# Two graph-attention layers: one graph's first normalisation on ScalarE, in a new order of steps

## The diff under test

A tuple `SCALAR_NORM` names the graphs, here graph 1 alone, whose layer-0 normalisation goes to ScalarE: the inverse root as exp(-0.5 * ln(var + eps)), and the rows as one activation with scale and shift per tile. VectorE makes the shift, -mean * rstd, in one small operation for all four tiles. GpSimd does nothing for `stats0` of that graph. The list of steps is arranged anew throughout; around the normalisation of graph 1 it is shown below. Elsewhere, the `mask` steps are (0,2,1), (0,3,0), (0,7,0), (1,2,0), (1,3,0), (1,11,0) before, as (graph, quad, pair), and (0,2,0), (1,2,1), (1,3,0), (1,3,1), (1,11,0) after.

```diff
+SCALAR_NORM = (1,)
 # ScalarE
+            def rstd0_of(g):
+                if g in SCALAR_NORM:
+                    act.wait_ge(stats0_ready[g], T)
+                    act.activation(ve0[g][:], mv0[g][:, :, 1], ACT.Ln, bias=eps[:, 0:1]).then_inc(variance0_ready[g], 1)
+                    act.wait_ge(variance0_ready[g], 1)
+                    act.activation(rstd0[g][:], ve0[g][:], ACT.Exp, scale=-0.5).then_inc(rstd0_ready[g], 1)
+
+            def norm0(g):
+                if g in SCALAR_NORM:
+                    act.wait_ge(shift0_ready[g], 1)
+                    for t in range(T):
+                        act.activation(xn[g][:, t, :], X[g][:, t, :], ACT.Identity, bias=shift0[g][:, t:t + 1],
+                                       scale=rstd0[g][:, t:t + 1]).then_inc(xn_ready[g], 1)
...
+                "stats0": rstd0_of, "norm0": norm0, "q1": q1, "k1": k1, "v": values, "scores1": exp1,
 # VectorE
             def norm0(g):
                 dve.wait_ge(rstd0_ready[g], 1)
+                if g in SCALAR_NORM:
+                    dve.scalar_tensor_tensor(out=shift0[g][:], in0=mv0[g][:, :, 0], scalar=-1.0, in1=rstd0[g][:],
+                                             op0=ALU.mult, op1=ALU.mult).then_inc(shift0_ready[g], 1)
+                    return
                 for t in range(T):
                     dve.tensor_scalar(xn[g][:, t, :], X[g][:, t, :], mv0[g][:, t, 0:1], rstd0[g][:, t:t + 1],
                                       ALU.subtract, ALU.mult).then_inc(xn_ready[g], 1)
 # GpSimd
             def rstd0_of(g):
+                if g in SCALAR_NORM:
+                    return
                 pool.wait_ge(stats0_ready[g], T)
 # the list, around the normalisation of graph 1
-    (0, 'max1', 0, 15), (1, 'context0', 3), (1, 'stats0'), (0, 'mrow1', 0), (0, 'q1', 1), (0, 'seed1', 0, 0),
-    (1, 'norm0'), (0, 'v', 0), (0, 'max1', 1, 0), (0, 'max1', 1, 1), (0, 'max1', 1, 2), (0, 'scores1', 0, 0),
-    (1, 'transpose', 0), (1, 'ones_row'), (1, 'transpose', 1), (0, 'v', 1), (0, 'seed1', 0, 1), (0, 'max1', 1, 3),
+    (0, 'max1', 0, 13), (0, 'max1', 0, 14), (0, 'max1', 0, 15), (1, 'context0', 3), (0, 'mrow1', 0), (1, 'stats0'),
+    (0, 'q1', 1), (0, 'v', 0), (1, 'norm0'), (0, 'max1', 1, 0), (0, 'max1', 1, 1), (0, 'max1', 1, 2),
+    (0, 'max1', 1, 3), (0, 'scores1', 0, 0), (1, 'transpose', 0), (1, 'transpose', 1), (0, 'max1', 1, 4),
+    (0, 'v', 1), (0, 'seed1', 0, 1), (1, 'q1', 0), (1, 'v', 0), (0, 'max1', 1, 5), (0, 'max1', 1, 6),
```

More of the change, by code:

```diff
@@ L35 @@
 ORDER = [
-    (0, 'prepare', 'folded'), (0, 'split', 0), (0, 'split', 1), (0, 'q0', 0), (0, 'prepare', 'bias'), (0, 'q0', 1),
[5 rows of a table removed]
-    (1, 'u', 1), (1, 'u', 2), (1, 'u', 3), (0, 'transpose', 0), (0, 'transpose', 1), (1, 'clip'), (1, 'floor'),
[36 rows of a table removed]
-    (0, 'project', 2), (1, 'high_output', 0), (0, 'project', 3), (0, 'stats1', 1), (0, 'stats1', 2),
[3 rows of a table removed]
-    (1, 'denominators1', 8), (1, 'inverse', 1), (1, 'scores1', 9, 0), (1, 'part', 0), (1, 'part', 1),
-    (1, 'ahead', 0), (1, 'low', 0), (1, 'low', 1), (1, 'scores1', 10, 0), (1, 'ahead', 1), (1, 'project', 0),
@@ L85 @@
[L85 to L89, removed]
@@ L90 @@
-    (1, 'centre', 2), (1, 'centre', 3), (1, 'finish', 2), (1, 'finish', 3), (1, 'project', 3),
+    (0, 'prepare', 'folded'), (0, 'split', 0), (0, 'split', 1), (0, 'prepare', 'bias'), (0, 'q0', 0), (0, 'q0', 1),
[5 rows of a table added]
+    (1, 'u', 1), (1, 'u', 2), (1, 'u', 3), (0, 'transpose', 0), (0, 'transpose', 1), (0, 'ones_row'), (1, 'clip'),
[30 rows of a table added]
+    (1, 'mask', 2, 1), (0, 'inverse', 1), (1, 'mask', 3, 0), (1, 'scores1', 2, 0), (1, 'denominators1', 0),
[4 rows of a table added]
+    (1, 'inverse', 0), (0, 'project', 1), (1, 'scores1', 7, 0), (1, 'seed1', 8, 0), (0, 'project', 2),
[5 rows of a table added]
@@ new lines @@
+    (1, 'part', 1), (1, 'ahead', 0), (1, 'low', 0), (1, 'low', 1), (1, 'scores1', 10, 0), (1, 'ahead', 1),
+    (1, 'scores1', 11, 0), (0, 'norm1', 3), (1, 'stats1', 0), (1, 'stats1', 1), (1, 'inverse', 2),
+    (1, 'mask', 11, 0), (1, 'project', 0), (1, 'project', 1), (1, 'centre', 0), (1, 'finish', 0), (1, 'centre', 1),
+    (1, 'part', 2), (1, 'values1', 8), (1, 'values1', 9), (1, 'denominators1', 9), (1, 'part', 3),
+    (1, 'values1', 10), (1, 'denominators1', 10), (1, 'denominators1', 11), (1, 'values1', 11), (1, 'low', 2),
@@ L91 @@
+    (1, 'low', 3), (1, 'finish', 1), (1, 'ahead', 2), (1, 'ahead', 3), (1, 'project', 2), (1, 'stats1', 2),
+    (1, 'stats1', 3), (1, 'centre', 2), (1, 'centre', 3), (0, 'output', 1), (1, 'finish', 2), (1, 'finish', 3),
+    (1, 'project', 3),
 ]
@@ L253, in two_layer_graph_attention @@
         ve0, rstd0 = sb_each("ve0", [P, T]), sb_each("rstd0", [P, T])
+        shift0 = sb_each("shift0", [P, T])
         mx1 = sb_each("mx1", [P, GROUPS, PER_GROUP, T])
@@ L323, in two_layer_graph_attention @@
         rstd0_ready = sem_each("rstd0_ready")
+        shift0_ready = sem_each("shift0_ready")
         xn_ready = sem_each("xn_ready")
@@ L955, in _ @@
                 "prepare": prepare, "split": split, "q0": q0, "u": context_rows, "floor": floor,
-                "exp0": exp0, "turn0": weights_turned, "transpose": rows_transposed, "q1": q1, "k1": k1, "v": values, "scores1": exp1,
+                "exp0": exp0, "turn0": weights_turned, "transpose": rows_transposed,
+                "stats0": rstd0_of, "norm0": norm0, "q1": q1, "k1": k1, "v": values, "scores1": exp1,
                 "log": log_adjacency, "seed1": seed1,
```

## What the kernel has to compute

```python
# layer 0
scores = einsum('bod,bid->boi', x @ Wq, x @ Wk) / sqrt(256)
attn = where(adj == 0, 0, softmax(where(adj == 0, -1e18, scores)))
y = x + einsum('boi,bie->boe', attn, x) @ Wc
x = (y - mean(y)) * rsqrt(var(y) + 1e-5) * gamma + beta      # rows of 256 channels
# layer 1, per head
logits = q @ k.T / sqrt(32) + log(clip(adj, 1e-8))
out = softmax(logits) @ v
x = layer_norm(x + concat(out) @ Wo.T)
```

## Where the time went without the edit

| | before |
|---|---|
| time, median of 3 runs | 162.68 us (162.26 to 162.91) |
| profiled execution: its time, span of its slowest core | 162.06 us, 160.3 us |
| spans of the 8 cores | 159.2 to 160.3 us |
| TensorE busy | 149.0 us (93%) |
| VectorE busy | 112.0 us (70%) |
| ScalarE busy | 95.5 us (60%) |
| GpSimd busy | 79.7 us (50%) |
| chain that ended last | PE 78%, DVE 9%, ACT 8%, issue 2% |

### Profiler output for the unedited kernel

One profiled execution on the slowest core, in us unless ns is written; L12 is line 12 of the kernel. 1 busy time (PEld: TensorE's weight loads), 2 busy tenths in 40 slices (PEclk: granted clock), 3 DMA queues, 4 the chain that ended last, 5 costly groups with the idle time before them and its releaser, 6 DMA issues.

```text
span 160.3 us, 2648 instructions; the slowest of 8 cores (159.2 to 160.3 us)
## 1 busy us (share of the span) xinstructions
PE 149.0 (93%) x932; PEld 92.5 (58%) x932; DVE 112.0 (70%) x238; ACT 95.5 (60%) x184; POOL 79.7 (50%) x87
## 2 busy tenths in 40 slices
PE   5999998999999889998799999999999999999870
PEld 1678877889787466576574355233323234859450
DVE  2146944698377999877769797868997341769873
ACT  3045538506845406069757797897997678967330
POOL 1000820923006804930019699979992370798930
PEclk9999999999999999999999999999999999999996
DMA  4799995000002841514306712660000000001032
GB/s 136 194 278 343 211 322 191 2 0 4 4 0 65 225 105 31 137 41 108 86 0 155 215 31 50 166 177 4 4 0 0 2 4 2 0 4 42 24 119 80
DMA packets 10045, 14.27 MB, mean 89 GB/s; under 512 B 2096, under 2 KB 6064, under 8 KB 10032
## 3 DMA queue, kind: packets, MB, share of 16 engines
q1 hardware_dynamic: 8496, 10.96, 24.0%
q0 software_dynamic: 1536, 3.15, 7.7%
HBM read 6.69 MB, written 1.05 MB: 48 GB/s over the span
## 4 chain that ended last, share of the span: by engine, by line
PE 78%; DVE 9%; ACT 8%; issue 2%; DVEq 0%; POOL 0%; POOLq 0%; ACTq 0%
PE scores L702 11%; PE misc L572 9%; PE misc L625 8%; PE denominators L737 7%; PE values L737 7%; PE misc L670 5%; PE misc L591 4%; PE misc L605 4%; PE scores L697 3%; PE misc L763 3%; PE scores L507 3%; PE values L728 2%; PE denominators L728 2%; PE misc L658 2%; ACT XNH L868 2%
## 5 line engine op out<-in xcount | busy, mean ns | idle before, releaser
L1083 DVE TENSOR_REDUCE mx<-misc 128x1 f32<-128x512 f32 x64 | 40.2, 681 | 4.7 <-PE misc L670 4.7
L436 POOL DMA_DIRECT2D KS<-K1H x32 | 16.1, 507 | 30.9 <-DVE K1L L1025 30.9
L1227 POOL TENSOR_TENSOR PR<-PR,ADJ 128x1024 f32<-128x1024 f32 x10 | 23.7, 2385 | 14.5 <-ACT PR L891 9.3
L891 ACT ACTIVATE PR<-scores 128x512 f32<-128x512 f32 x48 | 26.1, 596 | 8.0 <-PE scores L702 7.6
L702 PE MATMUL scores<-QS,KS 97*128 97x512 f32 x48 | 19.2, 463 | 0.0
L702 PEld LDWEIGHTS scores<-QS,KS 97*128 97x128 f32 x48 | 8.0, 187 | 15.6 <-ACT PR L891 7.8
L625 PE MATMUL misc<-U,P 128*128 128x257 f32 x64 | 15.2, 385 | 0.6 <-DVE X L1062 0.5
L670 PE MATMUL misc<-K1H,Q1H 32*128 32x512 f32 x64 | 13.1, 494 | 1.2 <-ACT ROWS L854 0.6
L914 ACT ACTIVATE scores<-ADJ 128x512 f32<-128x512 f32 x24 | 13.6, 612 | 0.0
L625 PEld LDWEIGHTS misc<-U,P 128*128 128x128 f32 x64 | 11.7, 189 | 3.1 <-issue 1.6
L1096 DVE TENSOR_TENSOR PR<-PR,ADJ 128x1024 f32<-128x1024 f32 x6 | 10.9, 1812 | 3.5 <-ACT PR L891 2.9
(11 more groups left out here) (172 smaller groups left out, 319.6 us busy)
## 6 DMA issues: line engine op xcount, KB each, us to landing
ADJ<-adj_t SPq DMA_DIRECT2D x2, 1024.0 KB, 12.3
KS<-K1H POOLq DMA_DIRECT2D x32, 64.0 KB, 2.3
QS<-Q1H SPq DMA_DIRECT2D x32, 64.0 KB, 2.2
P<-x_t SPq DMA_DIRECT2D x4, 256.0 KB, 7.7
X<-x SPq DMA_DIRECT2D x2, 512.0 KB, 13.9
KS<-K1L POOLq DMA_DIRECT2D x16, 64.0 KB, 2.3
QS<-Q1L SPq DMA_DIRECT2D x16, 64.0 KB, 2.4
out<-X SPq DMA_DIRECT2D x4, 256.0 KB, 2.4
```

Source lines behind the costliest of these rows:

```text
L436: queue.dma_start(stack[row:row + DK, PER_GROUP * group + h, :].bitcast(F32), src[part, group, :].bitcast(F32)).then_inc(loaded[g][group], ...
L891: act.activation(PR[quad % WEIGHT_BUFFERS][:, h, :], ST[n][:], ACT.Exp, scale=SCALE1).then_inc(exp_done, 1)
L1083: dve.tensor_reduce(mx1[g][:, group, h, t:t + 1], misc_bank(g, "max1", group, n)[:], AX.X, ALU.max, negate=True).then_inc(misc_drained["dv ...
L1227: pool.tensor_tensor(w, w, clipped, ALU.mult).then_inc(masked_pool, 1)
```

## Timing with the edit

Change in run time: +3.5%.

The kernel after takes 168.47 us (168.10 to 168.64) against 162.8 us beside it: a ratio of 1.0349, 95% interval 1.0316 to 1.0383. It is slower by about 5.7 us; 161.8 us was forecast.

What follows compares the result with a forecast made beforehand. TensorE was taken to bound most of the kernel, with about 2 us of idle time to win. About 1.1 us back from VectorE less some 0.2 for ScalarE gave -0.9: 162.7 to 161.8 us, range 160.3 to 163.5.

Steps and rivals of the forecast that it cites:

- the forecast's sum: Whole kernel: about 1.1 us back from VectorE, some 0.2 us taken by ScalarE; -0.9 us, 162.7 to 161.8 us.
- TensorE starves near graph 1's rows: TensorE idles 0.73 us from 55 to 62 and 1.34 us from 72 to 80; about 2 us could be won.
- The mask that goes from VectorE to GpSimd: One 1.81 us mask product moves to GpSimd where TensorE is full and weight buffers give slack; VectorE's list has five, not six.
- The chain from statistics to rows: Graph 1's normalisation: about as long, the power saved matched by two small operations, a hand-over, a query's high part, a values copy.
- The four row operations: Graph 1's rows: leave VectorE (1.37 us together) for ScalarE, at about 0.38 us each, as copies of 258 columns.
- the power's 1.04 us: Graph 1's normalisation: GpSimd's power, 1.04 us, leaves the chain.
- VectorE's relief: Near graph 1's rows: of VectorE's 1.37 us, about 1.1 us was to come back as earlier drained banks.
- The other side: ScalarE delays layer 1's first exponentials and transposed rows' split by 2.1 us, about 1 hidden: 163.8 us; over 0.5% slower: 0.22.
- ScalarE's added load: In ScalarE's fullest stretch, the added work takes back some 0.2 us of the gain.

## Afterwards

### Why the prediction was wrong

The main cause of the slower kernel is one place in the new list, far from the normalisation. A subtraction of VectorE with two inputs in SBUF (a low output part, 128 x 512) came up while GpSimd ran four masks and a residual without a pause. It took 4.58 us, against 1.07 in the kernel before and 0.68 where GpSimd is silent. Behind it stood the last four reductions of graph 1's maxima, where before there was one; TensorE waited 2.49 us for them and then worked at half clock for 3.4 us on seven cores, 6.8 us on the slowest. What the fall of the clock cost can be read against a core on which it did not fall: in the kernel with the new list and the old normalisation, core 1 had a gap of 2.69 us and kept its clock, and the same TensorE work behind the gap took 5.16 us there, about 6.7 us with 3.4 us at half clock, and 8.21 us on the slowest core of the change. So the fall cost some 1.5 us on seven cores and 3.05 us on the slowest, where 2.49 and 3.05 are 5.5 of the 6.0 us by which the longest span grew (160.3 to 166.3).

Two runs show the cause from both ends: with that one step moved behind the four reductions the kernel took 163.94 us (ratio to before 1.0080, against 1.0349 for the change), and with GpSimd's four masks left out (a part of the computation) and the step in its place it took 163.17 us (1.0055), the subtraction 0.68 us. With the new list and the old normalisation it took 167.49 us (1.0287), so that the list makes most of the loss.

The second cause is the move to ScalarE itself. Alone, on the old list, it made the kernel 0.9% slower (164.22 us); and with the subtraction moved, putting the normalisation back on GpSimd and VectorE brought the ratio from 1.0080 down to 1.0016 (162.44 us). So it costs 1.0 to 1.4 us, where the forecast's sum had a gain of 0.9 us.

Point by point:

- *TensorE starves near graph 1's rows, and the matrix work stays the same, so that idle time is all there is to win.* This bounds what could be won. It said nothing of what could be lost: a new gap, and a lower clock after it, in a stretch where TensorE had been fully busy.
- *The mask that goes from VectorE to GpSimd does no harm, since TensorE is full there and the weight buffers give slack.* This is the step that failed, and with it the rest of the new list, which the sum put at nothing. It looked at one mask in total and at the weights, where graph 0 alone gave GpSimd seven masks in place of five, four of them now in one run of 9.37 us followed by a residual. What was short was neither the weights nor GpSimd's time but VectorE's access beside GpSimd, and a subtraction with four awaited reductions behind it. Giving two of the masks back to VectorE with the subtraction left in its new place did not mend it: one mask then stood ahead of the subtraction, both met GpSimd's run, and the kernel took 166.44 us (1.0229). The profile before had a sign: one of its VectorE masks took 3.10 us while the others of its shape took as little as 1.22 us, and GpSimd was at work beside it.
- *The chain from statistics to rows stays about as long.* Failed. It grew from 3.18 to 4.33 us. The four row operations took 2.07 us on ScalarE, 1.37 on VectorE before; that is a mean of 0.59 us each where 0.38 was reckoned from copies out of PSUM of 258 columns. And the power's 1.04 us went without a gain: the inverse root was done at 69.31 us, but the shift only started at 70.59, because the list has VectorE's low part of a query projection before it, which waits for ScalarE. In the kernel before, the rows stood behind the same step and started at 70.76; now they start at 71.00.
- *VectorE's relief gives back about 1.1 us.* It did not. From 72 to 80 us VectorE was busy 3.72 us in place of 6.00, and TensorE idled 1.82 us in place of 1.34. Its longest wait there, 1.6 us, was for the low part of the transposed rows, which VectorE makes behind ScalarE's copies: the stretch waits for the chain through ScalarE, not for room on VectorE.
- *The other side: ScalarE's 2.1 us delay layer 1, 163.8 us.* ScalarE's side is the second cause, and 164.22 us, with the ScalarE move alone, is close to that price; whether it is by the added work, as this says, or by the late shift, no run shows. The sum had 0.2 us for ScalarE's added load, the forecast did not hold the delay the likelier case, and the larger loss was named nowhere.

The Trainium skill, on the page "SBUF — State Buffer", in the section "SBUF: two separate sides", says that VectorE and GpSimd share one pair of SBUF ports under an exclusive lock held for a whole instruction, which an operation of VectorE with two SBUF inputs needs against GpSimd operations that read SBUF. The traces agree: the subtraction ends 0.55 us after GpSimd's pause at 122.69 us, the reductions from PSUM keep their 0.63 us, and without the masks the subtraction takes 0.68 us. In one point the measurement differs, and it decides: the wait was for longer than one instruction. It started during the fourth of the masks, about 2.34 us each, and outlived the boundary at 120.32 us to the next GpSimd operation.

What stays open: why the clock stayed low twice as long on one core, and why it did not fall on core 1 in two of the kernels, after gaps of 2.69 and 2.03 us. Nor was the shift tried ahead of the query's low part, so how much of ScalarE's 1.0 to 1.4 us is the late shift is not known. In the kernel after, cores 4 to 7 also show a mean granted clock of 0.81 to 0.82 from 18 to 26 us, which cores 0 to 3, the slowest one among them, do not; it is unexplained. With the one step moved these four cores show such a stretch too, and there all eight spans lie within 161.0 to 161.4 us.

### What to carry to other kernels

Before giving GpSimd more elementwise work, look at where its operations will run without a pause, which two-input operations of VectorE come up there, and what stands behind those in VectorE's order: the price is the wait of the next engine, not the block itself. A blocked operation with nothing awaited behind it cost little here (2.31 us of block, TensorE busy 14.96 of 15 us); ahead of four awaited reductions it cost 4.5 us. And an engine's freed time is worth nothing where the stretch waits for a chain: time the new chain from its first input to its last output, with what the list puts between.

### What the runs showed of the hardware that was not expected

- Back-to-back GpSimd operations held VectorE's subtraction off over an instruction boundary, until a pause of 0.07 us between two dependent GpSimd operations; it ended 0.55 us after that pause began. A 1.31 us mask of VectorE used such a pause too, and the next GpSimd operation took 3.24 us in place of 2.38.
- A gap of 2.0 to 2.7 us in TensorE's work was followed by 3.4 us at half clock on most cores and 6.8 us on one (eight denominators 1.94 us in place of 1.06); on core 1 in two kernels a gap of 2.69 and one of 2.03 us were followed by none. On the slowest core a gap of 2.49 us cost 5.5 us.
- ScalarE's activation with a scale and a shift per partition took 0.59 us for 128 x 256 from SBUF, as long as its copy of 128 x 512 from PSUM (0.59 us).
